# A graph attention layer over an 8192 x 8192 adjacency: low and high table products of 256 and 258 columns, gathers moved behind the rows, plus masks ahead of the first turn

## The chip, the cores and the metric

One NeuronCore of a Trainium2 chip runs the whole kernel. The metric is the device time of one execution in microseconds. The profile is of one execution; its times count from the first instruction.

## The reference, cut to what matters

```python
h = jnp.maximum(_layernorm(x, axis=-1), 0.0)          # x: 8192 x 256
h = h @ W1 + b1                                       # 256 x 256
e = jax.nn.leaky_relu((h @ a1)[:, None] + (h @ a2)[None, :] + b2, 0.2)
attention = jnp.where(adj > 0, e, -1e12)              # adj: 8192 x 8192 int32, 0 or 1
attention = jax.nn.softmax(attention, axis=1)
out = x + jax.nn.elu(attention @ h)
```

## The kernel before, in words

The exponential of leaky_relu(s_i + t_j) is a product of a factor of the row and a factor of the column, once the sign of s_i + t_j is known. So there are two tables over the 8192 columns j, **plus** and **minus**, each with rows factor_j * [h_j, 1], that is 257 numbers, and a row i of the output is the sum of the plus table over its neighbours with positive sign and of the minus table over the others, the latter times gamma_i, divided by the sum of the last number. The rows are sorted by s_i into 64 tiles of 128: in the first tiles every sign is plus, in the last every one is minus, and a few in between are **mixed**. In this run tiles 0 to 56 are plus, 57 to 59 mixed, 60 to 63 minus.

**Tables.** Each table number is kept as two fp16 halves, high (`HIGH`) and low (`LOW`, scaled by 4096), in `tables[P, 2, CH, 2, ROW]`: 64 chunks of 128 columns j, for each chunk 264 fp16 places for the high half and 264 for the low. A table is made in 16 groups of four chunks. For a group ScalarE (ACT) writes factor * h in fp32 to a slot (`scale`, L549: four activations and a small one), then the high half (`high`, L556), and VectorE (DVE) the low one (`low_of`, L800). Groups 7, 9, 11, 13, 15 of the plus table have their high half made by DVE instead (`HIGH_BY_DVE`, L90, L810). Slots are used again: two lie apart, four (`spare`) in the last 16 chunks of the plus table itself, so ACT waits until the lows that read a slot are done (`SLOT_LAST`, L327), and group 12 until all of groups 0 to 11 are (L569). The minus table is made during tiles 1 to 15.

**A tile.** GpSimd (POOL) gathers its 128 rows of the adjacency by an indirect DMA per quad of 2048 columns (L433, 1 MB each) into `adj_ring`, which has one place per quad; the place is free when DVE has made the last mask from it (`s_last`). DVE makes a mask of fp8 from each quad (`make_masks`: L883 for a tile of one sign, L875 for the plus mask and L880 for the minus mask of a mixed one) and transposes it by 32 x 32 blocks into `turned` (L910, called a turn), which has two slots: a single tile T uses slot T % 2; a mixed one slot 0 for plus, slot 1 for minus. TensorE (PE) then runs 128 matmuls per table (L1168): 64 chunks, high and low in turn, each with the turned mask of the chunk as weights and 257 fp16 columns of the table moving, into a PSUM bank for each half. It waits until all four turns are there. 64 tiles and 3 second products make 67 groups of 128 matmuls.

**The tail of a tile.** ACT copies the high sum out (L595), DVE adds the low one (L928; L919 to L925 for a mixed tile), divides (`numerator`, L932: L935, L937, L939 and L940), ACT takes the exponential (L603, L604), DVE adds x (L948, L952), POOL stores (L464). The tail of tile T - 2 runs within tile T; for a mixed tile its `tile_sum` stands before the last plus turn, the rest after the minus turns.

**POOL's queue.** For each tile, in this order: wait and copy the index columns (`set_out`, L416, L419, L423), the parameters of a mixed tile (`parameters`, L437: one copy L441, four gathers of psi L444, one of gamma L448, and a wait until they have landed), the four gathers of the adjacency (`load_adj`), the rows of x for tile T - 2 (L458), the store of tile T - 3 (L464). DVE starts a mixed tile with a wait for these parameters (`s_par`, L958).

**DVE's mixed tile** (L955): for plus, then for minus, mask 0, mask 1, turn 0, mask 2, turn 1, mask 3, turn 2, [sum], turn 3. The plus turn 0 waits until PE has done with slot 0 (L885).

**The start.** After the projection (to 83 us) DVE sorts the rows; at L846 it waits for PE's picked row numbers, writes the indices of the adjacency rows, then thresholds and the mean of h (L858), reads the list lengths into registers (`list_ends`, L859) and makes the lows of groups 2 to 5. A branch (L1039) picks between few and many plus tiles; here the Else side runs: masks and turns of tile 0 with lows 6, 7, 8 between them, lows 9 to 15, then tile 1. PE takes the first tile group by group, as the lows come (L1219, L1186).

Of the kernel before, what the change touches and what calls it, by code (L numbers as in the profile page):

```python
# [41 lines left out]
F32 = mybir.dt.float32  # L42
F16 = mybir.dt.float16
# [7 lines left out]
P = 128  # L51
# [14 lines left out]
def adjacency_attention(nc, x, adj, w1, b1, a1, a2, b2, out):  # L66
# [5 lines left out]
    ROW = F + 8  # L72
# [17 lines left out]
    HIGH_BY_DVE = (7, 9, 11, 13, 15)  # L90
# [8 lines left out]
    with ctx:  # L99
# [8 lines left out]
        h32 = tables[:, MINUS, :, :, :].rearrange("p m a f -> p m (a f)").bitcast(F32)  # L108

        xs = tables[:, PLUS, :, :, :].rearrange("p m a f -> p (m a f)").bitcast(F32)[:, 0:CH * F]\  # L110
# [40 lines left out]
        spare = tables[:, PLUS, CH - CH // 4:CH, :, :].rearrange("p m a f -> p (m a f)").bitcast(F32)[:, 0:SPARE * TB * FD]\  # L151
            .rearrange("p (o k f) -> p o k f", o=SPARE, k=TB)
        st = sb("st", [P, 2, CH], F32)

        late = sb("late", [P, 4 * FD + 6 * F], F32)
        parts = late[:, 0:4 * FD].rearrange("p (b c f) -> p b c f", b=2, c=2)
        xt = late[:, 4 * FD:4 * FD + 2 * F].rearrange("p (b f) -> p b f", b=2)
        ot = late[:, 4 * FD + 2 * F:4 * FD + 4 * F].rearrange("p (b f) -> p b f", b=2)
        ex = late[:, 4 * FD + 4 * F:4 * FD + 5 * F]
        pos = late[:, 4 * FD + 5 * F:4 * FD + 6 * F]  # L160
# [53 lines left out]
        gamma_in = sb("gamma_in", [P, 2], F32)  # L214
        gamma_idx = sb("gamma_idx", [P, 2], U32)
        gathers = sb("gathers", [1, TILES], I32)
        psi_now = sb("psi_now", [P, QUADS], F32)
        adj_idx = sb("adj_idx", [P, QUADS, TILES], U32)
        row_idx = sb("row_idx", [P, TILES], U32)
# [6 lines left out]
        flag = sb("flag", [P, 1], F32)  # L226
        den = sb("den", [P, 1], F32)
# [47 lines left out]
        s_odd = sem("s_odd")  # L275
# [93 lines left out]
        def _(pool):  # L369
# [67 lines left out]
            def parameters(T, b, first=False):  # L437
                with pool.If(mixed(T, lists)):
                    gathered = pool.value_load(gathers[0:1, bass.ds(T, 1)], min_val=GATHERED, max_val=GATHERED * TILES)
                    wait_alone(pool, s_table, 48)  # L440
                    nc.gpsimd.tensor_copy(gamma_idx[:, b:b + 1], row_idx[:, bass.ds(T, 1)]).then_inc(s_gidx, 1)  # L441
                    for g in range(QUADS):
# [10 lines left out]
                with pool.Else():  # L453
                    pool.sem_inc(s_gidx, 1)
                    pool.sem_inc(s_par, 1)
# [12 lines left out]
            def pair(G, with_x, with_out):  # L468
                for b in range(2):
# [4 lines left out]
                    if with_x:  # L474
                        load_x(b)
# [783 lines left out]
```

## Time and profile before

| | |
|---|---|
| runs of the kernel (3) | 1113.48, 1114.8, 1115.53 us; median 1114.8 |
| the profiled execution | 1112.94 us |
| its span, first to last instruction | 1111.3 us |
| mean granted TensorE clock | 0.966 |
| PE matmuls busy | 1041.6 us, 94% of the span |
| DVE busy | 803.4 us, 72% |
| GpSimd busy | 678.6 us, 61% |
| ScalarE busy | 223.5 us, 20% |
| read from HBM | 286.9 MB, 266 GB/s with the writes |

The profiled execution's own time is 1.64 us above its span. Engines are written as the profile does: PE, PEld (its weight loads), DVE, ACT, POOL, SP. L with a number is a line of the kernel. The time in brackets in a row is the idle time of the engine ahead of it and what ended it.

### The profile page before, as it was taken

What the parts mean: (1) busy time and instruction counts of PE and PEld (TensorE: products, weight loads), DVE (VectorE), ACT (ScalarE), POOL (GpSimd) and SP (SyncE); (2) the same over time, 40 slices, a digit from 0 to 9 for tenths busy, and PEclk for the clock granted to TensorE, in tenths of its full rate; (3) what the DMA queues carried; (4) which work ended last, traced back from release to release, by engine and by line L of the source; (5) the groups of instructions that cost most, each with busy time, mean ns of one, the idle gap of its engine ahead of it and who ended that gap; (6) DMA issues with size and microseconds to landing.
All of it is one profiled execution on the core that took longest, in us unless ns stands there. A gap on an engine that the chain in (4) does not pass through costs nothing.

```text
span 1111.3 us, 25647 instructions
## 1 busy us (share of the span) xinstructions
PE 1041.6 (94%) x9067; PEld 917.1 (83%) x9067; DVE 803.4 (72%) x1352; ACT 223.5 (20%) x531; POOL 678.6 (61%) x684
## 2 busy tenths in 40 slices
PE   7994289999999999999999999999999999798996
PEld 6883168888888888888888888888888888587885
DVE  6868877877777766666666666666666664899772
ACT  5767442232222000000000000000000000000101
POOL 4760447666665677666666666666666666675651
PEclk9995589999999999999999999999999999899998
DMA  8600878888887888888888888888888884414870
GB/s 201 127 0 0 309 239 320 319 316 342 322 315 299 303 317 341 314 325 316 316 317 318 317 317 321 326 316 321 321 321 321 320 320 164 159 44 188 305 273 19
DMA packets 54266, 295.83 MB, mean 266 GB/s; under 512 B 8160, under 2 KB 17248, under 8 KB 21344
## 3 DMA queue, kind: packets, MB, share of 16 engines
q0 software_dynamic: 43488, 285.25, 68.7%
q1 hardware_dynamic: 10752, 10.29, 4.2%
q8 instruction: 10, 0.16, 0.1%
q14 instruction: 16, 0.13, 0.0%
HBM read 286.92 MB, written 8.59 MB: 266 GB/s over the span
## 4 chain that ended last, share of the span: by engine, by line
PE 84%; DVE 7%; issue 3%; DMA 2%; POOL 2%; SPq 1%; ACT 1%; DVEq 0%; POOLq 0%; ACTq 0%
PE acc L1168 79%; PE acc L1108 4%; DVE tables L803 1%; PE acc L1100 1%; SPq L341 1%; DVE work L883 1%; POOL psi_in L444 1%; DMA adj_ring<-in_adj,adj_idx_now 1%; DVE work L875 1%; DVE work L880 1%; DMA tables<-in_x 1%; DVE work L910 1%; POOL out_idx_now L423 0%; ACT scaled L551 0%; DVE work L793 0%
## 5 line engine op out<-in xcount | busy, mean ns | idle before, releaser
L1168 PE MATMUL acc<-tables,work 128*128 128x257 f16 x8576 | 951.9, 274 | 29.1 <-DVE work L910 29.1
L1168 PEld LDWEIGHTS acc<-tables,work 128*128 128x128 fp8e4 x8576 | 842.9, 98 | 138.2 <-issue 30.1
L433 POOL DMA_INDIRECT adj_ring<-in_adj,adj_idx_now x248 | 323.4, 1304 | 222.2 <-issue 135.2
L883 DVE TENSOR_SCALAR work<-adj_ring 128x2048 fp8e4<-128x2048 int32 x244 | 333.9, 1383 | 85.9 <-DMA adj_ring<-in_adj,adj_idx_now 58.4
L910 DVE STREAM_TRANSPOSE work<-work 128x512 uint32<-128x512 uint32 x268 | 186.7, 698 | 85.1 <-PE acc L1168 84.7
L464 POOL DMA_INDIRECT out<-late,out_idx_now x64 | 150.7, 2354 | 109.0 <-DVE late L952 99.8
L603 ACT ACTIVATE late<-late,rden 128x256 f32<-128x256 f32 x64 | 32.5, 508 | 499.3 <-DVE late L940 499.3
L595 ACT ACTIVATE late<-acc 128x257 f32<-128x257 f32 x64 | 24.6, 385 | 328.7 <-PE acc L1168 328.7
L458 POOL DMA_INDIRECT late<-in_x,x_idx_now x64 | 65.1, 1017 | 19.5 <-issue 18.9
L948 DVE SCALAR_TENSOR_TENSOR late<-late 128x256 f32<-128x256 f32 x64 | 27.3, 426 | 65.7 <-ACT late L604 65.7
L1108 PE MATMUL acc<-adj_ring 128*128 128x258 f32 x256 | 66.7, 384 | 2.2 <-DVE adj_ring L696 1.4
L406 POOL TENSOR_TENSOR late<-late,tables 128x256 f32<-128x256 f32 x63 | 45.8, 728 | 21.8 <-DVE tables L681 13.0
L1108 PEld LDWEIGHTS acc<-adj_ring 128*128 128x128 f32 x256 | 43.9, 191 | 7.1 <-DVE adj_ring L696 1.7
L551 ACT ACTIVATE scaled<-tables,fac_low 128x256 f32 (+1 forms) x96 | 40.7, 495 | 4.1 <-DVE tables L803 2.6
L681 DVE SCALAR_TENSOR_TENSOR tables<-acc,late,adj_ring 128x258 f32<-128x258 f32 x64 | 30.6, 479 | 12.0 <-PE acc L1108 12.0
L875 DVE SCALAR_TENSOR_TENSOR work<-adj_ring,psi_now,tau 128x2048 fp8e4<-128x2048 int32 x12 | 31.3, 2616 | 10.7 <-DMA adj_ring<-in_adj,adj_idx_now 10.3
L433 POOL DMA_INDIRECT adj_ring<-in_adj,adj_idx x8 | 11.4, 1430 | 38.1 <-DVE adj_idx L852 27.1
L532 ACT ACTIVATE adj_ring<-tables,late 128x256 f32<-128x256 f32 x64 | 32.0, 499 | 8.6 <-DVE late L667 8.6
L803 DVE SCALAR_TENSOR_TENSOR tables<-tables,scaled 128x1028 f16<-128x1028 f16 (+1 forms) x24 | 29.6, 1232 | 5.0 <-ACT tables L557 4.7
L928 DVE SCALAR_TENSOR_TENSOR late<-acc,late 128x257 f32<-128x257 f32 x61 | 23.7, 388 | 13.1 <-ACT late L595 13.1
L604 ACT ACTIVATE late<-late,rden 128x256 f32<-128x256 f32 x64 | 31.5, 493 | 0.0
L880 DVE SCALAR_TENSOR_TENSOR work<-adj_ring,work 128x2048 fp8e4<-128x2048 int32 x12 | 30.5, 2570 | 0.0
(161 smaller groups left out, 416.9 us busy)
## 6 DMA issues: line engine op xcount, KB each, us to landing
tables<-in_x SPq DMA_DIRECT2D x24, 256.0 KB, 10.5
adj_ring<-in_adj,adj_idx_now POOLq DMA_INDIRECT x248, 8.6
tables<-in_x SPq DMA_DIRECT2D x12, 128.0 KB, 3.9
tau<-tau_tbl SPq DMA_DIRECT2D x4, 256.0 KB, 8.5
late<-in_x,x_idx_now POOLq DMA_INDIRECT x64
out<-late,out_idx_now POOLq DMA_INDIRECT x64, 7.7
tables<-in_x SPq DMA_DIRECT2D x8, 64.0 KB, 2.2
adj_ring<-in_w SPq DMA_DIRECT2D x1, 256.0 KB, 2.8
```

Of the source, the lines that this page charges most:

```text
L406: nc.gpsimd.tensor_tensor(hsum, hsum, h32[:, m, 0:F], ALU.add).then_inc(s_hs, 1)
L433: nc.gpsimd.indirect_dma_start(adj_ring[:, g, :], None, adj_rows, bass.IndirectOffsetOnAxis(ap=rows, axis=0))\
L458: nc.gpsimd.indirect_dma_start(xt[:, b, :], None, x, bass.IndirectOffsetOnAxis(ap=x_idx_now[:, b:b + 1], axis=0))\
L464: nc.gpsimd.indirect_dma_start(out, bass.IndirectOffsetOnAxis(ap=out_idx_now[:, b:b + 1], axis=0), ot[:, b, :], None)\
L551: nc.scalar.activation(dst[:, k, 0:F], h32[:, m0 + k, 0:F], ACT.Copy, scale=fac_low[:, c, bass.ds(m0 + k, 1)])
L803: nc.vector.scalar_tensor_tensor(out=tables[:, c, bass.ds(m0, TB), LOW, 0:FD], in0=tables[:, c, bass.ds(m0, TB), HIGH, 0:FD], scalar=-LOW_ ...
L875: nc.vector.scalar_tensor_tensor(out=dst, in0=src, scalar=psi_now[:, g:g + 1], in1=tau[:, :].rearrange("p (e w) -> p e w", e=PACK), op0=AL ...
L880: nc.vector.scalar_tensor_tensor(out=dst, in0=src, scalar=0.0, in1=dst, op0=ALU.is_gt, op1=ALU.subtract, saturate=False).then_inc(s_last, 1)
L883: nc.vector.tensor_scalar(dst, src, 0, None, ALU.is_gt, saturate=False).then_inc(s_last, 1)
L910: nc.vector.transpose(turned[:, where, :, R * g:R * g + R, :].rearrange("p b r e -> p b (r e)").bitcast(U32), masks[:, g, :, :].rearrange( ...
L1108: last = nc.tensor.matmul(bank[RING + k % RING][:, 0:FE], hnT[:, k % RING, a, :], w1_sb[:, a, :], start=(a == 0), stop=(a == KK - 1))
L1168: last = nc.tensor.matmul(acc[b][where][a][:, 0:FD], turned[:, slot_, m % PB, :, m // PB], tables[:, c, m, a, 0:FD], start=(m == 0), stop= ...
```

## The change

**Columns.** A chunk's two halves now follow each other without a gap: `PITCH` = 528 fp16 places, high from 0 (257 numbers), low from 257. The sum of weights comes first in a half, then the 256 of h. The high product takes places 0 to 257, which are the whole high half and the low half's first number, 258 columns; the low product the other 256. `numerator` adds the two parts of the sum of weights with one more operation.

**High halves.** `HIGH_BY_DVE` is gone: ACT makes all 16. The wait of group 12 for lows 0 to 11 becomes one in each of groups 12 to 15, for lows 0 to 8, 9, 10, 11; a spare slot now lies within the chunks of its own group.

**Start.** Low 2 moves ahead of the wait at L846, lows 3 to 5 ahead of `list_ends`. The two sides of DVE's branch change places, so that the side that runs here follows directly.

**Mixed tiles.** POOL gathers the parameters of tile T + 1 after the adjacency rows and x rows of tile T; the wait for the parameters of tile T (`arrived`) stands behind its adjacency rows. DVE makes all four plus masks, then the sum of tile T - 2, then the four plus turns; the minus part is as before.

```diff
-        tables = sb("tables", [P, 2, CH, 2, ROW], F16)
+    PITCH = 2 * FD + 14
+    HALF = (slice(0, FD), slice(FD, 2 * FD))
+        tables = sb("tables", [P, 2, CH, PITCH], F16)
...
-            def parameters(T, b, first=False):
+            def parameters(T, b):
                 with pool.If(mixed(T, lists)):
-                    gathered = pool.value_load(gathers[0:1, bass.ds(T, 1)], ...)
                     wait_alone(pool, s_table, 48)
+                    nc.gpsimd.tensor_copy(psi_idx[:, b, :], adj_idx[:, :, bass.ds(T, 1)]...).then_inc(s_gidx, 1)
                     nc.gpsimd.tensor_copy(gamma_idx[:, b:b + 1], row_idx[:, bass.ds(T, 1)]).then_inc(s_gidx, 1)
+                    wait_alone(pool, s_gidx, T * 2 + 2)
                     for g in range(QUADS):
...
-                    wait_alone(pool, s_gather, gathered)
-                    pool.sem_inc(s_par, 1)
...
+            def arrived(T):
+                with pool.If(mixed(T, lists)):
+                    gathered = pool.value_load(gathers[0:1, bass.ds(T, 1)], ...)
+                    wait_alone(pool, s_gather, gathered)
+                    pool.sem_inc(s_par, 1)
+                with pool.Else():
+                    pool.sem_inc(s_par, 1)
...
                     set_out(T, b, with_x, with_out[b], G)
-                    parameters(T, b)
                     load_adj(T, b)
+                    arrived(T)
                     if with_x:
                         load_x(b)
+                    parameters(T + 1, 1 - b)
                     if with_out[b]:
                         store(T - 3, 1 - b)
...
                 scale(slot_of_group(j), PLUS, j * TB, j + 1)
-                if j == 12:
-                    act.wait_ge(s_low, 12 + CREDIT["s_low"])
-                if j in HIGH_BY_DVE:
-                    act.sem_inc(s_hi, 1)
-                else:
-                    high(slot_of_group(j), PLUS, j * TB)
+                if j >= 12:
+                    act.wait_ge(s_low, j - 3 + CREDIT["s_low"])
+                high(slot_of_group(j), PLUS, j * TB)
...
+            plus_low(2)
             dve.wait_ge(s_quads, 1)
...
             put(nc.vector.tensor_scalar(hmean[:, :], bank[MEAN][:, 0:F], 1.0 / N, None, ALU.mult))
+            for j in range(3, 6):
+                plus_low(j)
             lists = list_ends(dve)
             plus_end = plus_pairs(dve, 1)
-            for j in range(2, 6):
-                plus_low(j)
...
             def numerator(S, b):
                 dve.wait_ge(s_sum, S + (1 + CREDIT["s_sum"]))
+                nc.vector.scalar_tensor_tensor(out=total[:, :], in0=parts[:, b, 0, FD:FE], scalar=1.0 / LOW_SCALE,
+                                               in1=parts[:, b, 0, 0:1], op0=ALU.mult, op1=ALU.add).then_inc(s_tail, 1)
...
-                for c in (PLUS, MINUS):
-                    for g in range(QUADS):
-                        make_masks(T, g, MIXED, c)
-                        if g:
-                            turn(T, b, g - 1, MIXED, c)
-                    if c == PLUS and not first(nth):
-                        with dve.If(lists[0] < T - 1):
-                            tile_sum(T - 2, b, MIXED)
-                        with dve.Else():
-                            tile_sum(T - 2, b, ONE_PLUS)
-                    turn(T, b, QUADS - 1, MIXED, c)
+                for g in range(QUADS):
+                    make_masks(T, g, MIXED, PLUS)
+                if not first(nth):
+                    with dve.If(lists[0] < T - 1):
+                        tile_sum(T - 2, b, MIXED)
+                    with dve.Else():
+                        tile_sum(T - 2, b, ONE_PLUS)
+                for g in range(QUADS):
+                    turn(T, b, g, MIXED, PLUS)
+                for g in range(QUADS):
+                    make_masks(T, g, MIXED, MINUS)
+                    if g:
+                        turn(T, b, g - 1, MIXED, MINUS)
+                turn(T, b, QUADS - 1, MIXED, MINUS)
...
-            with dve.If(lists[0] < STEPS):
+            with dve.If(STEPS - 1 < lists[0]):
...
-                    last = nc.tensor.matmul(acc[b][where][a][:, 0:FD], turned[:, slot_, m % PB, :, m // PB],
-                                            tables[:, c, m, a, 0:FD], start=(m == 0), stop=(m == CH - 1))
+                    cols = (slice(0, FE), slice(FE, 2 * FD))[a]
+                    last = nc.tensor.matmul(acc[b][where][a][:, 0:(FE, F)[a]], turned[:, slot_, m % PB, :, m // PB],
+                                            tables[:, c, m, cols], start=(m == 0), stop=(m == CH - 1))
```

## Rows read from the trace of the kernel before

**Rows 1.** The page: the span.

```profile
span 1111.3 us, 25647 instructions
...
```

**Rows 2.** Groups by line, whole span: busy us, mean ns, idle before.

```profile
...
L1168 PE MATMUL acc<-tables,work 128*128 128x257 f16 x8576 | 951.9, 274 | 29.1 <-DVE work L910 29.1
...
L937 DVE TENSOR_TENSOR den<-late,flag 128x1 f32<-128x1 f32 x64 | 10.2, 160 | 2.2
...
```

**Rows 3.** Windows of PE: length, busy us (matmuls), granted clock, DMA share, GB/s.

```profile
...
154.95:164.95 10.00, 10.00 (x74) 0.81 0.96 367
1016.12:1026.12 10.00, 10.00 (x79) 0.86 0.37 120
200.00:900.00 700.00, 700.00 (x6366) 1.00 0.85 318
...
```

**Rows 4.** Timeline of PE in three windows from 133.5, 133.6 and 138.2 us.

```profile
133.14 0.85 PE L1168 MATMUL acc<-tables,work 128*128 128x257 f16 x3
...
133.36 5.12 PE L1168 MATMUL acc<-tables,work 128*128 128x257 f16 x23
...
137.87 0.61 PE L1168 MATMUL acc<-tables,work 128*128 128x257 f16 x2
```

**Rows 5.** Timeline of the start: start us, length, engine, operation.

```profile
...
110.36 0.23 DVE L848 TENSOR_SCALAR adj_idx<-acc,quad 128x8 uint32<-128x8 f32 x1 [1.35 <-PE acc L1153]
...
111.58 1.12 POOL L433 DMA_INDIRECT adj_ring<-in_adj,adj_idx  x1 [27.10 <-DVE adj_idx L852]
...
112.24 0.42 DVE L858 TENSOR_SCALAR hmean<-acc 128x256 f32<-128x256 f32 x1
...
114.35 4.69 DVE L803 SCALAR_TENSOR_TENSOR tables<-tables 128x1028 f16<-128x1028 f16 x4 [1.69 <-issue]
...
115.62 1.71 ACT L551 ACTIVATE tables<-tables,fac_low 128x256 f32<-128x256 f32 x4 [5.94 <-DVE tables L803]
...
120.38 1.38 DVE L883 TENSOR_SCALAR work<-adj_ring 128x2048 fp8e4<-128x2048 int32 x1 [1.33 <-issue]
...
125.60 0.66 DVE L810 TENSOR_SCALAR tables<-scaled 128x1028 f16<-128x1028 f32 x1
...
137.57 1.07 ACT L557 ACTIVATE tables<-scaled 128x1028 f16<-128x1028 f32 x1 [9.52 <-DVE tables L803]
...
147.00 2.64 DVE L883 TENSOR_SCALAR work<-adj_ring 128x2048 fp8e4<-128x2048 int32 x2
...
149.20 1.25 POOL L433 DMA_INDIRECT adj_ring<-in_adj,adj_idx_now  x1 [13.56 <-DVE work L883]
...
154.95 13.25 PE L1168 MATMUL acc<-tables,work 128*128 128x257 f16 x102 [5.25 <-DVE work L910]
...
165.48 1.38 DVE L883 TENSOR_SCALAR work<-adj_ring 128x2048 fp8e4<-128x2048 int32 x1 [0.51 <-DMA adj_ring<-in_adj,adj_idx_now]
...
```

**Rows 6.** Timeline of the mixed tiles.

```profile
...
945.60 0.71 DVE L910 STREAM_TRANSPOSE work<-work 128x512 uint32<-128x512 uint32 x1 [5.66 <-PE acc L1168]
...
953.44 58.46 PE L1168 MATMUL acc<-tables,work 128*128 128x257 f16 x512 [7.99 <-DVE work L910]
...
964.14 1.28 DVE L910 STREAM_TRANSPOSE work<-work 128x512 uint32<-128x512 uint32 x2
...
970.19 5.22 DVE L875 SCALAR_TENSOR_TENSOR work<-adj_ring,psi_now,tau 128x2048 fp8e4<-128x2048 int32 x2 [0.44 <-DVE gamma_low L961]
...
983.15 5.03 DVE L880 SCALAR_TENSOR_TENSOR work<-adj_ring,work 128x2048 fp8e4<-128x2048 int32 x2
984.04 4.92 POOL L444 DMA_INDIRECT psi_in<-psi_tbl,adj_idx_now  x1 [0.30 <-issue]
...
995.16 0.94 POOL L433 DMA_INDIRECT adj_ring<-in_adj,adj_idx_now  x1 [3.12 <-DVE work L880]
...
1001.00 2.70 DVE L875 SCALAR_TENSOR_TENSOR work<-adj_ring,psi_now,tau 128x2048 fp8e4<-128x2048 int32 x1 [1.96 <-DMA adj_ring<-in_adj,adj_idx_now]
...
1016.12 2.09 PE L1168 MATMUL acc<-tables,work 128*128 128x257 f16 x9 [4.22 <-DVE work L910]
...
```

More of the change, by code:

```diff
@@ L150, in adjacency_attention @@
         scaled = sb("scaled", [P, 2, TB, FD], F32)
-        spare = tables[:, PLUS, CH - CH // 4:CH, :, :].rearrange("p m a f -> p (m a f)").bitcast(F32)[:, 0:SPARE * TB * FD]\
-            .rearrange("p (o k f) -> p o k f", o=SPARE, k=TB)
+        spare = tables[:, PLUS, CH - SPARE * TB:CH, :].rearrange("p (o k) f -> p o (k f)", o=SPARE).bitcast(F32)[:, :, 0:TB * FD]\
+            .rearrange("p o (k f) -> p o k f", k=TB)
         st = sb("st", [P, 2, CH], F32)
[L155 to L160, printed above, removed]
+        late = sb("late", [P, 4 * FE + 6 * F], F32)
+        parts = late[:, 0:4 * FE].rearrange("p (b c f) -> p b c f", b=2, c=2)
+        xt = late[:, 4 * FE:4 * FE + 2 * F].rearrange("p (b f) -> p b f", b=2)
+        ot = late[:, 4 * FE + 2 * F:4 * FE + 4 * F].rearrange("p (b f) -> p b f", b=2)
+        ex = late[:, 4 * FE + 4 * F:4 * FE + 5 * F]
+        pos = late[:, 4 * FE + 5 * F:4 * FE + 6 * F]
         taken = [0]
@@ L450, in parameters @@
                       .then_inc(s_gather, 16)
+                with pool.Else():
+                    pool.sem_inc(s_gidx, 2)
+            def arrived(T):
+                with pool.If(mixed(T, lists)):
+                    gathered = pool.value_load(gathers[0:1, bass.ds(T, 1)], min_val=GATHERED, max_val=GATHERED * TILES)
                     wait_alone(pool, s_gather, gathered)
@@ L482, in _ @@
             lists = list_ends(pool)
-            parameters(0, 0, True)
+            parameters(0, 0)
+            arrived(0)
+            parameters(1, 1)
             load_adj(1, 1, True)
-            parameters(1, 1, True)
+            arrived(1)
+            parameters(2, 0)
             pool.sem_inc(s_ic, 6)
@@ L594, in tile @@
                 act.wait_ge(s_sum, T + (CREDIT["s_sum"] - 1))
-                first = nc.scalar.activation(parts[:, b, 0, :], acc[b][bank_of(b, what)][HIGH][:, 0:FD], ACT.Copy)
+                first = nc.scalar.activation(parts[:, b, 0, :], acc[b][bank_of(b, what)][HIGH][:, 0:FE], ACT.Copy)
                 if what == MIXED:
-                    nc.scalar.activation(parts[:, b, 1, :], acc[b][1][HIGH][:, 0:FD], ACT.Copy,
+                    nc.scalar.activation(parts[:, b, 1, :], acc[b][1][HIGH][:, 0:FE], ACT.Copy,
                                          scale=gamma[:, bass.ds(T, 1)]).then_inc(s_copy, 1)
@@ L1037, in single_pair @@
                     tile_single(G * 2 + b, b, G, sum_before)
-            with dve.If(lists[0] < STEPS):
-                for j in range(6, STEPS):
-                    plus_low(j)
-                dve.wait_ge(s_tau, 64)
-                with dve.Fori(0, STEPS // 2) as v:
-                    for o in range(2):
-                        minus_low(v * HG + o * TB, o, v * 2 + (STEPS + o + 1))
-                pair(0)
-                pair(1)
-                with dve.Fori(2, STEPS // 2) as G:
-                    pair(G)
-            with dve.Else():
+            with dve.If(STEPS - 1 < lists[0]):
                 dve.sem_inc(s_psi, 3)
@@ L1075, in _ @@
                     minus_low(CH - HG + b * TB, b, STEPS + STEPS - 1 + b)
+            with dve.Else():
+                for j in range(6, STEPS):
+                    plus_low(j)
+                dve.wait_ge(s_tau, 64)
+                with dve.Fori(0, STEPS // 2) as v:
+                    for o in range(2):
+                        minus_low(v * HG + o * TB, o, v * 2 + (STEPS + o + 1))
+                pair(0)
+                pair(1)
+                with dve.Fori(2, STEPS // 2) as G:
+                    pair(G)
             with dve.If(0 < plus_end):
```

67 lines of the change are left out of this document (30 added, 37 removed).

## The prediction

> **What bounds the kernel now.** I read the page first, then the groups by line, the windows of PE, and the timeline where PE stood still. The span is 1111.3 us [rows 1]; the profiled execution's own time is 1112.94 us, 1.9 below the median of the runs, 1114.8. The sum below is a difference against the profiled execution, and I take it off the median. PE's 8576 matmuls of 257 columns were busy 951.9 us, and PE stood still before them for only 29.1 us, always for a turn of DVE [rows 2]. Between 200 and 900 us about 6364 of them start, one per 110.0 ns, at the full clock [rows 3]: there PE alone sets the time, and POOL, ACT and DVE have room. The 29.1 us are four pauses: before the first group, 5.25 before group 1 (the start at 154.95) [rows 5], 7.99 before group 57 and 4.22 before group 61, at the first and the third mixed tile [rows 6]. So the change can gain in three places: the length of a matmul, the start, and the two pauses at the mixed tiles.
>
> **Columns.** The sum of columns stays 514 per chunk, so by columns alone nothing changes. But at 1.2 GHz 22 steps lie between the matmuls at 133.14 and 137.87 us (21 from 133.36, since the 23 that begin there end with the two that begin at 137.87) [rows 4], 215.0 ns each: 258/1.2 = 215.0, while 257/1.2 = 214.2. I read this as 257 columns taking the time of 258. At 2.4 GHz that makes 107.5 + 2.5 = 110.0 [rows 3]; then 256 columns take 109.2 and the pair saves 0.83 ns. The Trainium skill, TensorE: Matmul & The Clock Gate, Back-to-back issue gap, counts N/2.4 + 2.5 ns with N as it is; by it 258 and 256 take what two of 257 take, and the term would be zero. Groups 1 to 56 and 61 to 66, 62 x 64 pairs, stand on the path: **-3.3 us**; in groups 0 and 57 to 60 a wait for DVE swallows it. The low half's columns now start 516 bytes into a chunk, not 528. No row shows such a start; I take 0, the bound above is a rival.
>
> **Start.** (1) Low 2 (a fourth of 4.69 us, 1.17) fits into the 1.35 us that DVE idled before 110.36 [rows 5]. Lows 3 to 5 follow the mean at 112.24 and end at 116.2; reading the list ends, 2.0 us, lies over the last of them and ends near 117.1. The branch side follows directly. (2) The first quad is issued at 111.58; a quad issued alone at 995.16 let its mask start at 1001.00, 5.8 later [rows 5, 6]. So mask 0 of tile 0 starts near 118.0, not 120.38. Tile 2's four quads, issued from 149.20, let the fourth mask start 16.3 later, at 165.48; for tile 0 that is 127.9. (3) With lows 6 to 8 between, turn 3 ends near 130.6 (before, 132.6). DVE is rid of five high halves of 0.66 [rows 5]. (4) ACT gets low 2 at 110.2 instead of waiting until 115.62, and its five more high halves, 1.07 each, fit before 124; groups 12 and 13 no longer wait for low 11, where ACT stood still 9.52 us until 137.57. (5) Last in the chain: low 12 ends at 135.4, then ACT scales 14, high 14, scales 15, high 15, that is 2 x (1.8 + 1.07) = 5.7, then low 15, 1.25: 142.4. Before, tile 1's first mask started right behind low 15 at 147.00. So tile 1, and PE's group 1 after it, come **4.6 us** earlier, 150.35 for 154.95. If ACT is late everywhere the gain is 0; if its tail is hidden, 7. PE ends group 0 near 147, so a pause of 3 us remains. Group 2 has about 0.4 us to spare.
>
> **Clock.** After the pauses of 5.25 and 4.22 us the granted clock averaged 0.81 and 0.86 over 10 us, with 74 and 79 matmuls where some 92 would be: 2.0 and 1.4 us lost [rows 3]. What a pause of 3 us costs no row shows: between 0 and 1.4. I take 1.4, as 4.22 is the nearest pause: **-0.5** at group 1. At group 57 a loss of either size is covered, since PE then waits for DVE at group 59.
>
> **First mixed tile.** Before, turn 0 started at 945.60, when PE had left slot 0, and masks 2 and 3 (2.61 each) came behind it. Now all four and the sum are done while PE works on tile 56: its rows are issued ahead of the five gathers and their wait, 5 x 1.2 less what POOL now does before (about 4 us), and by the 16.3 above less the mask its last quad is there well before PE is free. Four turns, 1.28 for two [rows 6], take 2.5, so PE starts 2.8 us after its end instead of 7.99: **-5.2 us**.
>
> **From group 57 to group 61.** DVE is the bound here, before 1016.12 - 953.44 = 62.7 us. After: 12.3 for the minus part, 5.0 for the tail and the parameters (0.2 more, below), 10.4 for four masks, 0.4 sum, 2.5 turns: 30.6 to the plus turns of tile 58, against PE's 28.1, so a new pause of 2.3 us. The same again with 1.2 for the sum of a mixed tile would make 61. But POOL is in the way. The gather that began at 984.04, within two minus masks running without a gap from 983.15 to 988.18, took 4.92 and ended 0.8 after the second [rows 6]; it did not get in between. The Trainium skill, SBUF - State Buffer, Who interferes with whom, states that an operation of DVE with two inputs in SBUF locks the shared port for its whole length, and the trace agrees with it. Now four plus masks run without a gap for 10.4 us. Behind them stand the gathers for tile 59, the store and the copies, and behind these the rows of tile 59. Counted from the end of group 57's plus turns: the masks run from 17.3 to 27.7 and hold the first gather to 28.5; two more take 0.94 + 0.3 each, as the issue at 995.16; the fourth is held by minus masks 0 and 1 (30.4 to 35.4) to 36.2, gamma by mask 2 to 39.2, the store by mask 3 to 42.3, then the copies, and the first row gather starts at 43.6 (in the old order 995.16 - 953.15 = 42.0), the last ends at 48.3, the parameter signal, now behind it, comes at 49.4. DVE would have been ready at 45.9. Mask 0 starts at 50.8, the turns end at 64.9: **+2.2 us**. The pause before group 61 is then 6.4, not 4.22, and costs 1.7 of clock, **+0.3**. If gathers slip in, the stretch is 61.0: 3.9 less. If they are held one mask more, 2.6 more.
>
> **Small.** The extra operation of `numerator` is a tiny one of 0.16 [rows 2], 0.2 with its wait. In single tiles DVE's slack hides it; if that were gone, 60 x 0.2. After the last tile it is on the path: **+0.2**. One more branch per tile on POOL, the 258th column of ACT's copy and low writes at odd places cost nothing while those engines have room.
>
> **Sum:** -3.3 - 4.6 - 0.5 - 5.2 + 2.2 + 0.3 + 0.2 = -10.9. The profiled execution would take 1102.0, the runs 1103.9.
>
> **Rivals.**
> - *Gathers slip between the masks.* For: the rows show one held gather, and in pairs, not in fours. Against: that one did not get in. Time: 1103.9 - 3.9 = 1100.0. Chance 0.17.
> - *The columns bring nothing*, as the skill's formula has it. Mechanism: the half column of the 1.2 GHz rows is a constant and not a rounding. For: 110.0 fits 257 with another constant too. Against: 215.0. Time: 1103.9 + 3.3 = 1107.2. Chance 0.12.
> - *The start does not move*: ACT, with all 16 high halves, sets the end of the first tables as late as before. For: the last lows alternate with ACT. Against: ACT idled 5.94 + 9.52 us there [rows 5] and gets 5.3 of work. Time: 1103.9 + 5.1 = 1109.0. Chance 0.1.
> - *Slower: reads of the low half from a 4-byte boundary.* Place: each low matmul. It decides where it eats the 10.9 us: 10.9 / 3968 (those of 62 groups) = 2.7 ns each; at 5 ns each the time is 1103.9 + 19.8 = 1123.7. Against: high halves at multiples of 32 bytes and low ones at 16 run alike, 110.0. Chance 0.06.
>
> **Numbers.** My forecast has 0.5, the rivals 0.45, the rest small mixtures. The range 1097.5 to 1110 takes in the first three rivals and combinations of the first with a clock loss of 0; the fourth and worse delays on POOL are left out. A measurement of this kernel tells 0.2% from no change, 2.2 us. Faster 0.89, same 0.04, slower 0.07.
>
> **What would show it.** Steps of 110.0 and 109.2 ns in turn in the stretch from 200 us; PE's group 1 starting near 150.4; pauses of PE near 2.8, 2.3 and 6.4 us before groups 57, 59 and 61; in tile 58 four L875 masks back to back with one gather of POOL as long as they, and the row gathers of tile 59 starting after the last minus mask. An even step of 110, a pause before 61 under 4 us, or group 1 near 155 would each prove a step wrong.

## The result, and the profile after

The changed kernel takes 1107.13 us (median of 4 runs, 1106.06 to 1108.33), the kernel before 1115.16 (4 runs, 1113.48 to 1115.66). The ratio is 0.9935, 95% interval 0.9923 to 0.9947: faster by 8.0 us, 0.65%, a small gain that is clear of the noise. The profiled execution took 1107.0 us, 5.9 less than the one of before.

The page's first line, the groups by line, and the windows of PE (length, busy us and matmuls, granted clock, DMA share, GB/s), to be read beside [rows 1], [rows 2] and [rows 3]:

```profile
span 1105.3 us, 25903 instructions
...
```

```profile
...
L1179 PE MATMUL acc<-tables,work 128*128 128x258 f16 (+1 forms) x8576 | 955.7, 273 | 22.2 <-DVE work L915 16.3 <-issue 5.9
...
```

```profile
...
150.31:160.31 10.00, 10.00 (x76) 0.83 0.98 351
950.52:960.52 10.00, 10.00 (x68) 0.73 0.40 129
1010.93:1020.93 10.00, 10.00 (x91) 1.00 0.36 116
200.00:900.00 700.00, 700.00 (x6334) 1.00 0.85 317
...
```

In the stretch from 200 to 900 us PE issued 6334 matmuls where it had issued 6366. That is 110.5 ns each, not 110.0 and not the 109.6 that I forecast. In the records the steps are 109.2 and 111.9 ns in turn, 221.1 a pair, where before they were 220.0 and I expected 219.2. The first 10 us of group 57 hold 68 matmuls at a granted clock of 0.73; those of group 61 hold 91 at 1.00.

The timeline of the start, beside [rows 5]:

```profile
...
109.77 1.23 DVE L812 SCALAR_TENSOR_TENSOR tables<-tables 128x1028 f16<-128x1028 f16 x1
...
113.24 3.50 DVE L812 SCALAR_TENSOR_TENSOR tables<-tables 128x1028 f16<-128x1028 f16 x3
...
118.48 1.52 DVE L888 TENSOR_SCALAR work<-adj_ring 128x2048 fp8e4<-128x2048 int32 x1 [1.75 <-DMA adj_ring<-in_adj,adj_idx]
...
128.97 1.07 ACT L569 ACTIVATE tables<-scaled 128x1028 f16<-128x1028 f32 x1 [3.09 <-DVE tables L812]
...
131.06 17.02 PE L1179 MATMUL acc<-tables,work 128*128 128x258 f16 x128 [12.99 <-DVE work L915]
...
135.47 1.71 ACT L563 ACTIVATE scaled<-tables,fac_low 128x256 f32<-128x256 f32 x4 [2.29 <-DVE tables L812]
...
142.34 2.65 DVE L888 TENSOR_SCALAR work<-adj_ring 128x2048 fp8e4<-128x2048 int32 x2
...
150.31 2.09 PE L1179 MATMUL acc<-tables,work 128*128 128x258 f16 x9 [2.23 <-DVE work L915]
...
```

Low 2 stands ahead of the indices, lows 3 to 5 run from 113.24, mask 0 starts at 118.48, and ACT waits 3.09 and 2.29 us at two places where it waited 9.52. Tile 1's masks start at 142.34 and PE's group 1 at 150.31. All of this is within 0.6 us of the forecast.

The timeline of the mixed tiles, beside [rows 6]:

```profile
...
933.73 7.79 DVE L880 SCALAR_TENSOR_TENSOR work<-adj_ring,psi_now,tau 128x2048 fp8e4<-128x2048 int32 x3 [0.74 <-DMA adj_ring<-in_adj,adj_idx_now]
...
935.08 7.22 POOL L447 DMA_INDIRECT psi_in<-psi_tbl,psi_idx  x1 [0.31 <-issue]
...
944.74 2.49 DVE L915 STREAM_TRANSPOSE work<-work 128x512 uint32<-128x512 uint32 x4 [2.92 <-PE acc L1179]
...
950.52 59.35 PE L1179 MATMUL acc<-tables,work 128*128 128x258 f16 x512 [5.94 <-issue]
...
964.22 10.27 DVE L880 SCALAR_TENSOR_TENSOR work<-adj_ring,psi_now,tau 128x2048 fp8e4<-128x2048 int32 x4 [0.46 <-DVE gamma_low L969]
965.03 10.24 POOL L447 DMA_INDIRECT psi_in<-psi_tbl,psi_idx  x1 [0.31 <-issue]
...
978.08 4.85 POOL L450 DMA_INDIRECT gamma_in<-gamma_tbl,gamma_idx  x1 [0.30 <-issue]
...
983.24 2.77 POOL L472 DMA_INDIRECT out<-late,out_idx_now  x1 [0.30 <-issue]
...
989.51 1.00 POOL L434 DMA_INDIRECT adj_ring<-in_adj,adj_idx_now  x1 [1.00 <-POOL out_idx_now L424]
...
995.48 2.68 DVE L880 SCALAR_TENSOR_TENSOR work<-adj_ring,psi_now,tau 128x2048 fp8e4<-128x2048 int32 x1 [2.38 <-DMA adj_ring<-in_adj,adj_idx_now]
...
999.22 7.76 DVE L880 SCALAR_TENSOR_TENSOR work<-adj_ring,psi_now,tau 128x2048 fp8e4<-128x2048 int32 x3 [1.05 <-DMA adj_ring<-in_adj,adj_idx_now]
...
1008.30 2.49 DVE L915 STREAM_TRANSPOSE work<-work 128x512 uint32<-128x512 uint32 x4 [0.16 <-issue]
...
1010.93 1.27 PE L1179 MATMUL acc<-tables,work 128*128 128x258 f16 x10 [1.06 <-DVE work L915]
```

The masks of tile 57 are made while PE works on tile 56, and its four turns take 2.49 us, from 944.74 to 947.23. But PE starts only at 950.52. The chain of waits between the two (start, length, what):

```profile
...
946.56 0.68 DVE work L915
947.24 3.29 issue
950.52 4.66 PE acc L1179 x21
```

The chain calls the 3.29 us "issue": no wait that the profile shows. PE's sequencer stood at two branches there, one of L1199 at 942.64 (3.85 us until its next instruction) and one of L1213 at 946.65 (3.48 us), and a queue of instructions (q8) moved 16 KB each at 940.88, 943.63, 947.79 and 950.86. Before, the first of them stood at 943.52 (3.81 us) too, but the turns were late enough to cover everything behind it.

The second thing to see is POOL beside DVE: a gather of 10.24 us (965.03) beside four masks that take 10.27 together (964.22), one of 7.22 beside three masks, and gamma and the store held in the same way. Behind them the rows of tile 59 come late: its first two masks wait 2.38 and 1.05 us for their DMA.

Where the time went, in the profiled executions, in us:

| term | forecast | measured |
|---|---|---|
| columns, groups 1 to 56 and 61 to 66 | -3.3 | +4.4 |
| group 1 starts | -4.6 | -4.6 |
| clock in group 1 | -0.5 | -0.2 |
| pause before group 57 | -5.2 | -2.1 |
| from the start of group 57 to that of 61 | +2.2 | -2.3 |
| clock in group 61 | +0.3 | -1.4 |
| after the last matmul | +0.2 | +0.2 |
| sum | -10.9 | -6.0 |

A measured term is a difference of starts of PE's groups of 128 matmuls: the groups are 14.15 us long for 14.08 (62 x 0.07); the pause before group 57 is 6.21 for 8.26, from the last matmul's start to the next one's; 57 to 61 is 60.41 for 62.68; the first group after the pause at 61 is 14.15 for 15.44. Unrounded the terms sum to -5.9.

### The profile page after: what moved, and what is told of

It reads as the page before. It is cut to its first block, busy times and chain, and to the rows that moved or that the text cites. A ratio compares the mean times of both kernels' runs of the same rounds, so it can differ in the third digit from the quotient of the medians.

```text
span 1105.3 us, 25903 instructions
## 1 busy us (share of the span) xinstructions
PE 1046.4 (95%) x9067; PEld 913.3 (83%) x9067; DVE 812.2 (73%) x1411; ACT 229.0 (21%) x536; POOL 720.4 (65%) x687
## 4 chain that ended last, share of the span: by engine, by line
PE 90%; DVE 5%; issue 2%; DMA 1%; SPq 1%; ACT 0%; POOL 0%; ACTq 0%; DVEq 0%; POOLq 0%
PE acc L1179 85%; PE acc L1118 4%; PE acc L1110 1%; SPq L342 1%; DVE tables L812 1%; DVE work L888 1%; DMA adj_ring<-in_adj,adj_idx 1%; DMA tables<-in_x 1%; DVE work L915 1%; DVE work L802 0%; ACT scaled L563 0%; DVE late L668 0%; DVE tau L803 0%; DVE tables L690 0%; DVE adj_ring L804 0%
## 5 line engine op out<-in xcount | busy, mean ns | idle before, releaser
L1179 PE MATMUL acc<-tables,work 128*128 128x258 f16 (+1 forms) x8576 | 955.7, 273 | 22.2 <-DVE work L915 16.3
L434 POOL DMA_INDIRECT adj_ring<-in_adj,adj_idx_now x248 | 338.7, 1366 | 166.2 <-issue 83.9
L888 DVE TENSOR_SCALAR work<-adj_ring 128x2048 fp8e4<-128x2048 int32 x244 | 336.6, 1398 | 64.7 <-DMA adj_ring<-in_adj,adj_idx_now 36.5
L472 POOL DMA_INDIRECT out<-late,out_idx_now x64 | 160.1, 2502 | 124.1 <-DVE late L960 120.2
L604 ACT ACTIVATE late<-acc 128x258 f32<-128x258 f32 x64 | 24.7, 386 | 306.4 <-PE acc L1179 306.3
L434 POOL DMA_INDIRECT adj_ring<-in_adj,adj_idx x8 | 14.3, 1784 | 33.5 <-DVE adj_idx L857 27.2
L447 POOL DMA_INDIRECT psi_in<-psi_tbl,psi_idx x12 | 30.4, 2530 | 5.1 <-issue 2.7
L933 DVE SCALAR_TENSOR_TENSOR late<-acc,late 128x256 f32<-128x256 f32 x61 | 23.6, 388 | 12.3 <-ACT late L604 12.3
```

The lines of the kernel that those rows point to most:

```text
L434: nc.gpsimd.indirect_dma_start(adj_ring[:, g, :], None, adj_rows, bass.IndirectOffsetOnAxis(ap=rows, axis=0))\
L472: nc.gpsimd.indirect_dma_start(out, bass.IndirectOffsetOnAxis(ap=out_idx_now[:, b:b + 1], axis=0), ot[:, b, :], None)\
L888: nc.vector.tensor_scalar(dst, src, 0, None, ALU.is_gt, saturate=False).then_inc(s_last, 1)
L1179: last = nc.tensor.matmul(acc[b][where][a][:, 0:(FE, F)[a]], turned[:, slot_, m % PB, :, m // PB], tables[:, c, m, cols], start=(m == 0), ...
```

## The experiments

Each edit is made to the changed kernel. Where only one time is given, the kernel ran once, with the profile.

### What the columns cost

**Both products of 257 columns, the low half again at 264 places:**

```diff
-    HALF = (slice(0, FD), slice(FD, 2 * FD))
+    HALF = (slice(0, FD), slice(264, 264 + FD))
...
-                    cols = (slice(0, FE), slice(FE, 2 * FD))[a]
+                    cols = HALF[a]
```

> Both products 257 columns again, low half back at 528 bytes, the extra operation of the tail gone; all else as in the changed kernel. If the column split is what costs (steps of 109.2 and 111.9 ns, 221.1 a pair), every step is 110.0 again, a group takes 14.08 us for 14.15, and the time falls by 62 x 0.07 = 4.4 to about 1102.7. If the slower pair comes from elsewhere in the change (POOL or DVE traffic), the steps stay and the time stays at 1107.

1103.74 us (4 runs, 1103.34 to 1105.34), ratio 0.9907 (0.989 to 0.9923): 3.4 less than the changed kernel. The windows of PE:

```profile
...
200.00:900.00 700.00, 700.00 (x6366) 1.00 0.85 318
...
```

6366 again, as before the change. So without its columns the change is better, and the columns as they were laid out cost time.

**258 and 256 columns, the 256 starting at 272 places (544 bytes):** the low half's first number stays at place 257 and is written by a small operation of its own.

```diff
-                nc.vector.scalar_tensor_tensor(out=tables[:, c, bass.ds(m0, TB), HALF[LOW]], ...)
+                nc.vector.scalar_tensor_tensor(out=tables[:, c, bass.ds(m0, TB), FD:FE], ...)
+                nc.vector.scalar_tensor_tensor(out=tables[:, c, bass.ds(m0, TB), 272:272 + F], ...)
...
-                    cols = (slice(0, FE), slice(FE, 2 * FD))[a]
+                    cols = (slice(0, FE), slice(272, 272 + F))[a]
```

> 258 and 256 columns as in the changed kernel, but the 256 of the low half start at 544 bytes of the chunk instead of 516; the low half's first number stays at place 257, written by a small operation of its own. Address theory: the steps become 110.0 and 109.2, a group 14.03 us, the time falls by 62 x 0.12 = 7.6, less 0.5 to 1 for 16 more small operations at the start: about 1100. Length theory (a product of 258 beside one of 256 costs 112 wherever it lies): steps 109.2 and 111.9, time 1107 to 1108.

1101.02 us (4 runs, 1098.99 to 1101.31), ratio 0.9873 (0.9857 to 0.989). Its window:

```profile
...
200.00:900.00 700.00, 700.00 (x6391) 1.00 0.85 320
...
```

With 6391 matmuls it is 109.5 ns each; the steps in the records are 110.0 and 109.2, as forecast. The number of columns is the same as in the change, so it is the start of the low half that cost the time.

**Other starts.** The same kernel with 264 and with 260 in the place of 272, and the tight layout of the change moved as a whole by 14 places, so that the high half starts at 28 bytes and the low product at 544:

```diff
-    HALF = (slice(0, FD), slice(FD, 2 * FD))
+    HALF = (slice(14, 14 + FD), slice(14 + FD, 14 + 2 * FD))
...
-                    cols = (slice(0, FE), slice(FE, 2 * FD))[a]
+                    cols = (slice(14, 14 + FE), slice(14 + FE, 14 + 2 * FD))[a]
```

> The tight layout of the changed kernel moved by 14 places: the high product starts at 28 bytes, the low one at 544. Address theory: the low product's extra 1.9 ns goes and the high product gets one like it, since 28 is no multiple of 16, so a pair stays near 221 ns, with 110 or more and 111 or more in the other order of steps. Rival, only the low product of 256 suffers from its place: 219.2 a pair.

| low product starts at | high at | time, us | one pair |
|---|---|---|---|
| 516 bytes (the change) | 0 | 1107.13 | 221.1 ns |
| 520 | 0 | 1105.54 | 221.1 |
| 528 | 0 | 1098.69 | 219.2 |
| 544 | 0 | 1101.02 | 219.2 |
| 544 | 28 | 1101.24 | 219.2 |

The pair is the measure to go by. The times mix in how much clock was lost behind PE's pauses: in the profiled executions group 1 took 14.02 us at 528 bytes and 15.69 at 544, with the same pair, and that is most of the 2.3 us between these two rows.

The window of the last:

```profile
...
200.00:900.00 700.00, 700.00 (x6390) 1.00 0.85 319
...
```

### What held PE at tile 57

**PE's code without the plus side of an odd tile,** which this input never takes there: the tiles before the first mixed one run in a loop of their own.

```diff
-                with pe.If(T < lists[0]):
-                    wait_alone(pe, s_tlast, T * 4 + (4 + CREDIT["s_tlast"]))
-                    matmuls(1, 0, 1, PLUS, ALL).then_inc(s_mlast, 1)
-                    pe.sem_inc(s_mfirst, 1)
+                with pe.If(T < lists[1]):
+                    wait_alone(pe, s_tfirst, T * 4 + 4)
+                    matmuls(1, 0, 0, PLUS, ALL).then_inc(s_mfirst, 1)
                 with pe.Else():
...
```

> PE's branch for an odd plus tile in the second loop, which is never taken, is left out, so the mixed code of tile 57 follows without a jump over 16 KB of instructions. Code theory: PE's pause before group 57 (start to start 6.2 us, 3.3 of it after the last turn) shrinks to about 3, set by the turns. The end of the stretch does not move, since the turns of tile 59 set the start of group 61: that pause grows from 1.3 to about 4.5, total 1105.5 to 1107.5 with the clock's share. Rival, PE waits for something of DVE or POOL: the pause stays 6.2.

1106.97 us (4 runs, 1104.53 to 1109.35), ratio 0.9925 (0.9909 to 0.9942). The timeline:

```profile
...
945.03 2.49 DVE L915 STREAM_TRANSPOSE work<-work 128x512 uint32<-128x512 uint32 x4 [2.43 <-PE acc L1179]
...
947.66 29.81 PE L1179 MATMUL acc<-tables,work 128*128 128x258 f16 x256 [2.79 <-DVE work L915]
...
977.96 28.46 PE L1179 MATMUL acc<-tables,work 128*128 128x258 f16 x256 [0.48 <-DVE work L915]
...
1011.41 0.80 PE L1179 MATMUL acc<-tables,work 128*128 128x258 f16 x3 [4.99 <-DVE work L915]
```

The branch of L1213 falls from 3.48 us to 0.08, and PE starts 2.79 us after its end, exactly what I had forecast for the change: four turns and no more. The time is the same, since from here to group 61 DVE is the bound: its turns for tile 59 end at 1011.26 (1010.79 in the changed kernel), and PE, 2.9 us earlier at tile 57, waits 4.99 instead of 1.06 before group 61. So the late start of PE cost nothing; it only moved a pause from one row to another.

**The plus masks and turns in their old order,** the gathers where the change puts them:

```diff
                 for g in range(QUADS):
                     make_masks(T, g, MIXED, PLUS)
+                    if g:
+                        turn(T, b, g - 1, MIXED, PLUS)
...
-                for g in range(QUADS):
-                    turn(T, b, g, MIXED, PLUS)
+                turn(T, b, QUADS - 1, MIXED, PLUS)
```

> Only the order of masks and turns in a mixed tile's plus part as before. The turns of tile 57 end near 952.2 instead of 947.2, and PE starts there at 952.4, not 950.5 (+1.9, not +5, since the code load hides the rest). No run of four masks is left to hold POOL: the longest gather is about 5 us, not 10. The turns of tile 59 end near 1013.3: in all +2.5 against the changed kernel, 1109.5. If the gathers held were the main loss, the turns of tile 59 end as early as in the changed kernel and the time is 1107.

1108.32 us (4 runs, 1107.23 to 1109.76), ratio 0.9941 (0.9925 to 0.9958): 1.2 above the changed kernel, and the two sets of runs overlap, so what follows rests on the traces. The timeline:

```profile
...
953.29 58.87 PE L1180 MATMUL acc<-tables,work 128*128 128x258 f16 x512 [7.99 <-DVE work L915]
...
970.22 5.22 DVE L880 SCALAR_TENSOR_TENSOR work<-adj_ring,psi_now,tau 128x2048 fp8e4<-128x2048 int32 x2 [0.46 <-DVE gamma_low L969]
...
971.49 4.73 POOL L447 DMA_INDIRECT psi_in<-psi_tbl,psi_idx  x1 [0.30 <-issue]
...
999.68 5.20 DVE L880 SCALAR_TENSOR_TENSOR work<-adj_ring,psi_now,tau 128x2048 fp8e4<-128x2048 int32 x2 [0.46 <-DVE gamma_low L969]
...
1013.69 2.48 PE L1180 MATMUL acc<-tables,work 128*128 128x258 f16 x21 [1.53 <-DVE work L915]
```

Two things part here. The pause before group 57 is that of before again (7.99), so it was the new order that shortened it, not the gathers. And the gather beside two masks takes 4.73, beside four 10.24. From the end of tile 57's plus turns to that of tile 59's, DVE takes 60.5 us in this kernel, 63.6 in the changed one, and 62.7 before (from PE's starts, [rows 6]). So the gathers ahead of their tile bring 2.2 us, and four masks in a row cost 3.1. They cost it by holding POOL: the first row gather for tile 59 starts 36.5 us after tile 57's plus turns here and 42.3 in the changed kernel, and the masks of tile 59 follow their parameters at once here (999.68, 0.46) where they waited 2.38 and 1.05 for rows there. I had forecast 64.9 for both together.

The Trainium skill (SBUF - State Buffer, Who interferes with whom) states that an operation of DVE with two inputs in SBUF contends with one of GpSimd that reads SBUF, over a shared pair of ports that is an exclusive lock. The trace agrees (10.24 us beside 10.27), and adds that nothing got in between the four masks, which follow each other without a gap.

### What moved the start

**Group 12 of ACT waits for lows 0 to 11 again:**

```diff
-                if j >= 12:
-                    act.wait_ge(s_low, j - 3 + CREDIT["s_low"])
+                if j == 12:
+                    act.wait_ge(s_low, 12 + CREDIT["s_low"])
```

> ACT's group 12 waits for lows 0 to 11 again and groups 13 to 15 for none; all 16 high halves still with ACT. If the finer waits carry the gain at the start, high 12 comes at 134.3 instead of 129.0, the chain scale, high, scale, high behind it ends low 15 at 145.2 for 142.4, and group 1 of PE starts near 153.1 instead of 150.3. If they do not, group 1 starts at 150.3.

**Lows 2 to 5 behind the reading of the lists again:**

```diff
-            plus_low(2)
             dve.wait_ge(s_quads, 1)
...
-            for j in range(3, 6):
-                plus_low(j)
             lists = list_ends(dve)
             plus_end = plus_pairs(dve, 1)
+            for j in range(2, 6):
+                plus_low(j)
```

> Lows 2 to 5 of the plus table behind the reading of the list lengths again, as before the change. ACT waits for low 2 again until about 115.6, mask 0 of tile 0 starts near 120.2 instead of 118.5, and group 1 of PE starts at 152 to 153 instead of 150.3. If the lows' place does not matter, 150.3.

The first took 1112.71 us, the second 1107.12. Their timelines, the first's and then the second's:

```profile
...
132.10 17.18 PE L1179 MATMUL acc<-tables,work 128*128 128x258 f16 x128 [14.46 <-DVE work L915]
...
135.44 1.07 ACT L569 ACTIVATE tables<-scaled 128x1028 f16<-128x1028 f32 x1 [9.99 <-DVE tables L812]
...
153.99 1.23 PE L1179 MATMUL acc<-tables,work 128*128 128x258 f16 x5 [4.70 <-DVE work L915]
...
```

```profile
...
131.14 16.57 PE L1178 MATMUL acc<-tables,work 128*128 128x258 f16 x128 [8.78 <-DVE work L914]
...
150.36 1.82 PE L1178 MATMUL acc<-tables,work 128*128 128x258 f16 x15 [2.66 <-DVE work L914]
...
```

With the old wait ACT stands still 9.99 us, as long as before, and group 1 starts 21.89 us after group 0, for 19.25 in the changed kernel and 22.19 before. With the lows behind the lists nothing is lost: 19.22, and group 0 itself starts where it did. So it is ACT's wait that carried the start, 2.6 of the 2.9 us by which the two groups came together. Moving lows 2 to 5 bought nothing, against my expectation: mask 0 comes at 119.36 without it and at 118.48 with it, but in the changed kernel masks 0 and 1 (118.48, 122.39) wait for their quads, and mask 2 starts at 125.73 in both. The other 1.7 us, by which group 0 started sooner, is not told apart. Two pieces can be seen: before, DVE stood 1.33 us between its last low and mask 0, which it no longer does even with the lows moved back, and it made a high half of 0.66 between the masks of tile 0 [rows 5]. But the start of group 0 also lies anywhere between 130.97 and 132.89 in kernels whose code up to there is the same.

### The old order from the second mixed tile on

The experiments point to a kernel: the low half at 544 bytes, PE without its dead side, and four masks first only in tile 57, where PE's work on tile 56 hides them, with the old order in tiles 58 and 59. The last part:

```diff
+                with dve.If(lists[0] < T):
+                    for g in range(QUADS):
+                        make_masks(T, g, MIXED, PLUS)
+                        if g:
+                            turn(T, b, g - 1, MIXED, PLUS)
+                    sum_of_before()
+                    turn(T, b, QUADS - 1, MIXED, PLUS)
+                with dve.Else():
...
```

> The changed kernel with the low columns at 544 bytes, PE's dead branch out, and four plus masks ahead of the first turn in the first mixed tile alone (in the later ones mask and turn alternate, so POOL gets in between). Against the run with the low columns at 544 bytes alone (1101.0): the pause before group 57 goes from 5.5 to 3.1, and the turns of tile 59 end 60.4 us after those of tile 57 instead of 63.6, so group 61 starts 2.8 to 3.2 earlier: 1098. If the two limits do not add up so, it stays at 1101.

1096.65 us (5 runs, 1095.76 to 1102.42), ratio 0.9858 (0.9837 to 0.9879), the lowest time here. The granted clock in 40 slices of the span (tenths) and a queue of instructions on its page (pieces, MB, share), then the timeline:

```profile
...
PEclk9995599999999999999999999999999999999998
...
q14 instruction: 18, 0.15, 0.0%
...
```

```profile
...
936.68 2.49 DVE L918 STREAM_TRANSPOSE work<-work 128x512 uint32<-128x512 uint32 x4 [3.62 <-PE acc L1193]
...
939.32 28.21 PE L1193 MATMUL acc<-tables,work 128*128 128x258 f16 x256 [2.79 <-DVE work L918]
...
969.40 28.21 PE L1193 MATMUL acc<-tables,work 128*128 128x258 f16 x256 [1.86 <-DVE work L918]
...
999.21 0.70 DVE L918 STREAM_TRANSPOSE work<-work 128x512 uint32<-128x512 uint32 x1
...
1000.06 3.12 PE L1193 MATMUL acc<-tables,work 128*128 128x258 f16 x27 [2.45 <-DVE work L918]
```

The pauses are 2.79, 1.86 and 2.45 us, and the granted clock stays at its full level from 135 us to 1087. From turns to turns (939.17 to 999.91) DVE takes 60.7.

Not all of the gain is the design's. Against the run with 544 bytes alone the profiled execution is 5.5 us shorter (1095.76 for 1101.31): the pause before group 57 gives 2.5 (3.06 for 5.54, start to start), and the clock 3.3, since groups 1 and 61 take 14.02 us each here and 15.69 there, after pauses of nearly the same length (3.79 and 2.72 for 3.92 and 2.91). The lengths of the pauses do not tell the two apart, and no run shows that the edit does, so I count it as luck; one of the five runs took 1102.42. Nor is it shown that this kernel beats the one with 528 bytes alone, whose single run took 1098.69 where the kernel before took 1115.81, a ratio of 0.985.

**The same with the tables as in the change, and the order alone:**

> The changed kernel's columns; PE's dead branch out, and four masks ahead of the first turn in the first mixed tile alone. Group 57 starts 3.1 us after group 56's last step and the turns of tile 59 end 60.4 us behind those of tile 57: group 61 starts near 1008, 3.2 less than the changed kernel, 1103.9. Each of the two alone brings 0 (seen for the branch) and 1.3.

> Only the second of the two: four masks ahead of the first turn in the first mixed tile alone. PE starts group 57 as late as in the changed kernel (code load, 6.2 us), and is then the bound up to group 61: that pause of 1.3 us goes, no more. 1105.8. If the held gathers do not matter, 1107.1.

Both missed by far. With PE's dead side out: 1121.61 us (4 runs, 1120.13 to 1121.69), ratio 1.0065 (1.0049 to 1.008). The order alone: 1124.25 (4 runs, 1122.21 to 1125.28), ratio 1.009 (1.0074 to 1.0105). That is slower than the kernel before. The same queue on the page of the first, then the chain of DVE around the step from tile 59 to tile 60, and the timeline there:

```profile
...
q14 instruction: 32, 0.26, 0.1%
...
```

```profile
...
1027.86 0.08 DVEq L1101
1027.94 6.32 issue
...
1034.70 2.03 issue
...
```

```profile
...
1037.42 2.63 DVE L888 TENSOR_SCALAR work<-adj_ring 128x2048 fp8e4<-128x2048 int32 x2 [9.72 <-issue]
...
1046.42 1.87 PE L1190 MATMUL acc<-tables,work 128*128 128x258 f16 x8 [5.40 <-DVE work L915]
...
```

This queue loaded 32 pieces of instructions of 8 KB, where the changed kernel had 16 and the one just above 18. I take it for DVE's, from its place in time: four of its loads begin between 1031.38 and 1037.35, beside the two branches shown. At each step of its loop over the last pairs (L1101) DVE stood at the branch 6.38, 6.40 and 5.68 us, and two of the three times 2.1 more at the next, L1051; mask 0 of tile 60, a tile of one sign, comes after 9.72 us without work. PE then pauses 7.9, 5.7 and 4.7 us before groups 59, 63 and 65, where the kernel without the dead side and with the change's order had 0.8 and none. The second kernel shows the same: 32 loads, and stalls of 6.49, 6.33 and 5.45 us. The order of masks did not do this: the kernel just above has the same loop of DVE, line for line, and its branch there costs nothing. What differs on DVE is 32 small operations, and their code, ahead of the loop, so the loop lies at another place.
The Trainium skill (Runtime: NRT & Kernel Launch, Instruction fetch mechanics) states that an engine keeps two blocks of its instructions, reads on in sequence, and must fetch the target of a branch outside of them before it goes on. The trace agrees in kind: 2.9 to 3.9 us for a branch of PE beside loads of 16 KB, 5.5 to 6.5 for one of DVE. In size it differs for DVE, if q14 is its queue: the Trainium skill has blocks of 16 KiB, and the loads here are of 8 KB.

## Why the prediction was right and wrong

The direction was right, the size was not: 10.9 us forecast, 8.0 measured (5.9 between the profiled executions). That it came so near is in part luck: the terms are off by up to 7.7 us, with both signs.

**Columns: wrong, and the largest.** The step that failed is "No row shows such a start; I take 0". The low half's start at 516 bytes costs 1.9 ns a pair, 7.7 us over 62 x 64 pairs, so the term is +4.4 and not -3.3; moving the start alone, from 520 to 528 bytes, takes the cost away. The other half of the step held: 257 columns take the time of 258, and 258 with 256 saves 0.83 ns, shown by the starts at 528 and 544 bytes. So the mechanism of my slower rival was there, at 1.9 ns, under the 2.7 at which it decides. The rival "columns bring nothing" named 1107.2, almost the time measured, by a mechanism that is out: its half column is a rounding.

**Start: right in total.** Mask 0 at 118.48 for 118.0, tile 1 at 142.34 for 142.4, group 1 at 150.31 for 150.35. Of my five steps, the ones on ACT's late groups carried most of it: that group 12 no longer waits for low 11, in (4), and the chain behind it, (5). Low 2 and lows 3 to 5, (1), and with them ACT's earlier start on the next slot, also in (4), bought nothing by themselves, as the run with them moved back shows. That ACT would be as late as before is out.

**First mixed tile: the mechanism right, its worth wrong.** The turns took 2.49 for 2.5. But "so PE starts 2.8 us after its end" left out PE's own path to its code: two branches of 3.85 and 3.48 us, which 8 us of waiting had covered. -5.2 became -2.1. Freed of one branch, PE starts at 2.79, and it gains nothing, as DVE is the bound up to group 61. I should have taken the pauses before 57 and the stretch to 61 as one sum; PE's lateness was used up within it.

**From 57 to 61: the mechanism shown, mis-sized.** POOL was held through all four masks, so the rival "gathers slip between the masks" is out. The chain on DVE took 63.6 for 64.9, as the row gathers of tile 59 came sooner than I counted (first at 989.51, 42.3 us after the plus turns, for 43.6). The first of the five gathers went at 963.75, ahead of the masks, so each of those behind it was held by a mask earlier in the row than I had it, and a copy (986.01, 2.24 us) was held in the place of the store. The 61 that I gave without POOL's wait does not come out of my own terms, which make 30.6 + 31.4 = 62.0; with the old order in tiles 58 and 59 it measured 60.5 and 60.7. The pauses 2.3 and 6.4 before groups 59 and 61 were none and 1.1 in the change, 0.5 and 5.0 once PE's branch was out; my test "a pause before 61 under 4 us" proves a step wrong, and it is PE's start and not POOL.

**Clock: not to be had from pauses.** I took 1.4 us for a pause near 3. Group 1 lost some 1.6 us after pauses of 2.5 to 2.6 in four kernels (from the last start to the next) and of 3.6, 3.7 and 3.9 in three more, and nothing after 2.9, 3.3, 3.4, 3.6 and 3.8 in five others. The -0.2 at group 1 is near my -0.5; the -1.4 at group 61 is a pause of 1.3 us without a loss.

**Small:** behind the last matmul the changed kernel takes 0.2 us more, as forecast for the operation added to `numerator`.

## What to carry to other kernels

Price the place of an operand as well as its length: a table packed tight moved the start of a product by 12 bytes and turned a gain of 3.3 us into a loss of 4.4; when no row shows such a start, give it a chance that moves the forecast, and look for a layout that keeps the old one. Before a wait is taken away, look at what the waiting engine does meanwhile, branches over long code too: they were free only under the wait. And after an edit of a loop with much code, read the queues of instructions on the page: twice as many loads were the sign of some 15 us lost, with the stalls at the branch of a loop.

## What the runs showed of the hardware that I had not expected

- A product of 256 fp16 columns from 516 or 520 bytes into a chunk makes a pair 1.9 ns longer than one from 528 or 544, at the full clock; at 1.2 GHz the pair takes 428.3 ns from 516 and from 544.
- Branches of PE over 128 matmuls and their weight loads take 2.9 to 3.9 us each, with loads of 16 KB beside them.
- The same loop of DVE costs nothing at its branch in one kernel and 5.7 to 6.4 us a step in another, with 18 and 32 loads of 8 KB.
- A gather of GpSimd takes 0.94 us alone, 4.73 beside two masks of DVE, 7.22 beside three and 10.24 beside four: it ended only after the last of them.
- Pauses of PE between 2.5 and 3.9 us before group 1 were followed by a lower granted clock in some kernels and not in others; what decides is open.
